# Wider stationary matrices for the block products of a scan: 128 columns with four blocks on the diagonal, placed by DMA

## Chip, cores and metric

One Trainium2 chip, 8 cores. Each core works on one of 8 batch elements (512 tokens of 128 features) and runs the same program; nothing is exchanged between cores. The metric is the device time in microseconds of the slowest core, the median of several executions.

## The reference

```python
# per batch element: x [512, 128], H = 8 heads of M = 16
h = layernorm(x) * (1 + ca) + sa
h1 = rmsnorm(h) * norm_w
v = h1 @ W_v.T                                    # [T, H, M]
gates = softmax((h1 @ W_a.T).reshape(T, H, M, M + 1))
a0, A = gates[..., 0], gates[..., 1:]             # [T, H, M], [T, H, M, M]
state_t = A_t @ state_{t-1} + a0_t * v_t          # 512 steps one after the other, per head
x = x + ga * (h + states.reshape(T, 128) @ W_out.T)
h = layernorm(x) * (1 + cb) + sb
x = x + gb * experts(h)     # router, 4 of 8 experts of 128 -> 2 x 256 -> 128, weighted sum
```

Everything is float32. The recurrence is the part that the change touches.

## The kernel before

**Layout.** The 128 partitions hold (head, row i). `gates` [128, 512, 17] holds for each token the row of A and, in column 0, a0*v. The 512 tokens are 8 parts h of 64 (`NPART`), a part 8 runs c of 8 tokens (`RUNS`, `RUN`).

**The scan in two stages.** Within a run, the 16x17 matrices of its tokens are multiplied up: level l (1 to 7) multiplies the matrix of token l by the product up to token l-1. A *unit* (h, l) does this for the 8 runs of part h at once. There are 56 units, in the order of the list `UNITS`; in `products` (lines 1217 to 1237) TensorE does a unit with 8 runs x 4 quadrants of 32 partitions (two heads each) = 32 float32 matmuls, each with a 32x32 stationary block from `turned` and 17 moving columns from `gates`; the profile shows two matmul records and two weight loads for one float32 matmul. The unit's result goes to PSUM (`step_bank`, two banks by turns). ScalarE copies it back to `gates` (line 447; level 7 to `whole`, lines 450 and 451), and POOL adds the token's input column (`add_inputs`, line 311), after which unit (h, l+1) may start. Ahead of a part's units, ScalarE writes its 16x16 matrices into 32x32 blocks with zeros beside them (`pads`, lines 439 and 440, tile `pad`), and VectorE transposes these blocks (`turn`, line 691, into `turned`, which has room for all 8 parts). Pads and turns are cut in two (`TURNS`): levels 1 to 3, then 4 to 7. The second stage is VectorE's: 64 runs one after the other, `scan_sum` (line 706) and `scan_turn` (line 713), then `fill_terms` and `fill_states` for the tokens between (lines 719 and 725), with `choose` on POOL.

**What stands around it.** First the two norms and the modulation (VectorE, ScalarE, POOL's inverse roots at lines 285 and 287; line 637 is the first VectorE step that needs the modulation); the logits of 4 groups of 128 tokens (TensorE lines 1182 and 1209, 18 matmuls of 128 moving columns each); softmax per part (`row_max`, `sub_max`, `gate_exp`, `row_sum`, `row_inverse`, `normalise`). After a group of 128 tokens is scanned: `project_y` (lines 1247, 1248), second norm, `turn_second_h`, `route` (line 1263, stationary 128x128, 8 moving columns), and for each of 8 experts `gate_up` (line 1281, 4 matmuls of 128 columns), `up_and_silu` on ScalarE, `clamp_up` and `hidden` on VectorE, `down` (line 1293, 2 matmuls) and `accumulate` on VectorE. Line 1302 (`modulation`) has a 128x128 stationary matrix and one moving column.

**Order.** Each engine's order is written out by hand in its block, with the units' places given by `products(a, b)` on TensorE, `steps_out(a, b)` on ScalarE and `adds(a, b)` on POOL, and semaphores between them. SP issues the loads at the start and the four stores at the end.

Of the kernel before, what the change touches and what calls it, by code (L numbers as in the profile page):

```python
# [8 lines left out]
ACT = mybir.ActivationFunctionType  # L9
AX_X = mybir.AxisListType.X  # L10

P = 128
NCORES = 8
D = 128
H = 8
M = 16
# [31 lines left out]
NPAD = 2  # L48
NB = 3


UNITS = [
# [27 lines left out]
def build_program(nc):  # L80
# [18 lines left out]
    with ExitStack() as ctx:  # L99
# [26 lines left out]
        g_abs = sb("g_abs", [P, 2, D])  # L126
        minus_half = sb("minus_half", [P, NCH])
        euler = sb("euler", [P, E])
        ident = cst[:, 0:P]
# [10 lines left out]
        sq_junk = sb("sq_junk", [P, D])  # L140
# [3 lines left out]
        hn = xh  # L144
        hnt = sb("hnt", [D, T])
# [8 lines left out]

        pad = sb("pad", [P, NPAD, RUNS, LEVELS, PAD])
        turned = sb("turned", [P, NPART, RUNS, LEVELS, PAD])
# [4 lines left out]
        terms = sb("terms", [P, RUNS, LEVELS, M1])  # L161
        prod = sb("prod", [P, WIDE])
# [21 lines left out]
        up = sb("up", [P, NB, KI * P])  # L184
        hid = sb("hid", [P, NB, KI * P])
# [48 lines left out]
        norm_ok, u_ok, pad_ok, turned_ok = sem("norm_ok"), sem("u_ok"), sem("pad_ok"), sem("turned_ok")  # L234
        step_ps, step_ok, step_u_ok = sem("step_ps"), sem("step_ok"), sem("step_u_ok")
# [17 lines left out]
        def _(sp):  # L253
# [24 lines left out]
        def _(pool):  # L278
            nc.gpsimd.memset(minus_half[:, :], -0.5).then_inc(pool_const, 1)
            nc.gpsimd.memset(euler[:, :], EULER).then_inc(pool_const, 1)  # L280
            nc.gpsimd.memset(states[:, :, :, 0:1], 1.0).then_inc(pool_const, 1)
            pool.wait_ge(pool_const, 3)
# [64 lines left out]
            adds(0, 1)  # L347
            inputs_u(1)
            adds(1, 6)
            inputs_u(2)  # L350
            adds(6, 11)
            inputs_u(3)
            adds(12, 15)
            inputs_u(4)
            adds(15, 19)
            adds(20, 26)
            inputs_u(5)
            adds(27, 28)
            inputs_u(6)
            choose(0)  # L360
            adds(28, 33)
            adds(34, 39)
            inputs_u(7)
            adds(39, 40)
            adds(41, 42)
            choose(1)
            adds(42, 47)
            second_rstd(0)
            choose(2)
            adds(48, 52)  # L370
            router_exp(0)
            choose(3)
            adds(53, 54)
            second_rstd(1)
            adds(54, 55)
            choose(4)
            router_exp(1)
            choose(5)
            second_rstd(2)
            choose(6)  # L380
# [6 lines left out]
        def _(act):  # L387
# [44 lines left out]
            def pads(h, part):  # L432

                act.wait_ge(norm_ok, h + 1)
                if h >= NPAD:
                    act.wait_ge(turned_ok, NT * (h - NPAD) + part + 1)
                lo, hi = TURNS[part]
                source = gates_of(h)[:, :, lo:hi, 1:M1]
                nc.scalar.activation(pad[:, h % NPAD, :, lo - 1:hi - 1, 0:M], source, ACT.Copy, scale=even).then_inc(pad_ok, 1)  # L439
                nc.scalar.activation(pad[:, h % NPAD, :, lo - 1:hi - 1, M:PAD], source, ACT.Copy, scale=odd).then_inc(pad_ok, 1)  # L440

# [60 lines left out]
            hn_out(0)  # L502
            squares(1)
# [5 lines left out]
            gate_up_bias()  # L509
            first_v_out()  # L510
            gate_exp(1)
            logits_out(1, 2, 5)
            pads(0, 0)
            pads(0, 1)
            logits_out(2, 0, 3)
            steps_out(0, 1)
            logits_out(2, 3, 5)
            pads(1, 0)
            steps_out(1, 2)
            pads(1, 1)  # L520
            gate_exp(2)
            steps_out(2, 3)
            logits_out(3, 0, 2)
            steps_out(3, 5)
            logits_out(3, 2, 3)
            steps_out(5, 6)
            gate_exp(3)
            steps_out(6, 7)
            pads(2, 0)
            steps_out(7, 8)  # L530
            pads(2, 1)
            gate_exp(4)
            steps_out(8, 9)
            logits_out(3, 3, 4)
            steps_out(9, 10)
            logits_out(3, 4, 5)
            steps_out(10, 13)
            pads(3, 0)
            steps_out(13, 14)
            pads(3, 1)  # L540
            steps_out(14, 16)
            pads(4, 0)
            steps_out(16, 17)
            pads(4, 1)
            steps_out(17, 21)
            gate_exp(5)
            steps_out(21, 23)
            gate_exp(6)
            steps_out(23, 28)
            pads(5, 0)  # L550
            steps_out(28, 29)
            pads(5, 1)
            steps_out(29, 30)
            pads(6, 0)
            steps_out(30, 31)
            pads(6, 1)
            steps_out(31, 32)
            gate_exp(7)
            steps_out(32, 39)
            pads(7, 0)  # L560
            steps_out(39, 40)
            pads(7, 1)
            steps_out(40, 50)
            second_h_out(0)
            steps_out(50, 52)
            up_and_silu(0, 0)
            up_and_silu(0, 1)
            steps_out(52, 54)
            combine_out(0)
            up_and_silu(0, 2)  # L570
            bias_out(0)
            up_and_silu(0, 3)
            up_and_silu(0, 4)
            steps_out(54, 55)
            second_h_out(1)
            up_and_silu(0, 5)
            up_and_silu(0, 6)
            up_and_silu(0, 7)
            steps_out(55, 56)
            combine_out(1)  # L580
            up_and_silu(1, 0)
            up_and_silu(1, 1)
            up_and_silu(1, 2)
            bias_out(1)
            up_and_silu(1, 3)
            up_and_silu(1, 4)
            up_and_silu(1, 5)
            second_h_out(2)
# [855 lines left out]
```

## Time and profile before

| | us |
|---|---|
| median of 3 runs (lowest, highest) | 210.84 (208.28, 212.74) |
| the profiled execution, slowest core | 209.2 |
| its span, first to last instruction (core 7) | 207.1 |
| spans of the 8 cores | 203.9 to 207.1 |

| engine | busy us | share |
|---|---|---|
| TensorE matmul | 140.3 | 68% |
| TensorE weight loads | 128.6 | 62% |
| VectorE | 143.9 | 70% |
| ScalarE | 98.2 | 47% |
| POOL | 49.2 | 24% |

Each busy time is the sum over the span of 207.1 us. PE is TensorE's matmuls, PEld its weight loads (which overlap them), DVE VectorE, ACT ScalarE, SPq the DMA-issuing queue of SyncE. The profile's clock row gives the TensorE clock that was granted, as a share of 2.4 GHz; it has two levels, 2.4 and 1.2 GHz.

### The profile page before, as it was taken

How to read it: one execution, taken by the hardware profiler on the slowest of the kernel's cores; microseconds unless marked ns; L12 is line 12 of the kernel's file. 1: busy time of each engine (PE TensorE's matmuls, PEld its weight loads, DVE VectorE, ACT ScalarE, POOL GpSimd, SP SyncE). 2: the span in 40 equal slices, each digit the busy share in tenths (PEclk: the TensorE clock that was granted, in tenths of full speed). 3: DMA queues.
4: the chain of work that ended last, by engine and by line, in shares of the span. 5: the costliest groups of instructions: out<-in, count | busy, mean ns of one | idle time of the engine just before them, and what ended most of it. 6: DMA issues, size and time to landing. Idle time of an engine off the chain costs nothing. (4 is left out here: it accounts for less than half of the span.)

```text
span 207.1 us, 9554 instructions; the slowest of 8 cores (203.9 to 207.1 us)
## 1 busy us (share of the span) xinstructions
PE 140.3 (68%) x4164; PEld 128.6 (62%) x4164; DVE 143.9 (70%) x457; ACT 98.2 (47%) x284; POOL 49.2 (24%) x115
## 2 busy tenths in 40 slices
PE   0297399759455345455346458799988599788993
PEld 0096299649345345355345456799977589676983
DVE  1347399999466727387706736756899889999665
ACT  2222868966255233356116112184555175636970
POOL 2320000442102002451001415350252126121300
PEclk9999969966655555555555555555999969999999
DMA  3998000000000000000000000000000000000000
GB/s 91 274 305 303 21 0 8 3 3 3 8 3 8 3 3 6 3 3 6 3 3 6 3 3 6 5 3 5 3 0 5 13 0 0 13 4 0 2 16 13
DMA packets 2937, 6.01 MB, mean 29 GB/s; under 512 B 968, under 2 KB 2128, under 8 KB 2640
## 3 DMA queue, kind: packets, MB, share of 16 engines
q1 hardware_dynamic: 2464, 5.34, 8.3%
q8 instruction: 33, 0.54, 1.1%
q10 hardware_dynamic: 432, 0.07, 0.2%
q14 instruction: 8, 0.07, 0.1%
HBM read 5.14 MB, written 0.26 MB: 26 GB/s over the span
## 5 line engine op out<-in xcount | busy, mean ns | idle before, releaser
L1235 PE MATMUL ps<-gates,turned 32*32 32x17 f32 x3584 | 52.5, 205 | 42.6 <-issue 39.6
L1235 PEld LDWEIGHTS ps<-gates,turned 32*32 32x32 f32 x3584 | 48.8, 143 | 46.9 <-issue 42.3
L1281 PE MATMUL ps<-h2t,gu_sb 128*128 128x128 f32 x256 | 38.4, 307 | 0.6 <-ACT sg L482 0.4
L447 ACT ACTIVATE gates<-ps 128x136 f32<-128x136 f32 x48 | 13.7, 286 | 50.0 <-PE ps L1235 50.0
L1281 PEld LDWEIGHTS ps<-h2t,gu_sb 128*128 128x128 f32 x256 | 35.2, 218 | 1.7 <-ACT sg L482 1.3
L311 POOL TENSOR_TENSOR gates<-gates,u_sb 128x8 f32<-128x8 f32 x48 | 14.0, 293 | 73.9 <-ACT gates L447 73.7
L691 DVE STREAM_TRANSPOSE turned<-pad 128x768 f32<-128x768 f32 (+1 forms) x16 | 17.5, 1103 | 17.5 <-ACT pad L440 17.5
L478 ACT ACTIVATE up<-ps,bgu 128x128 f32<-128x128 f32 x64 | 20.5, 381 | 17.1 <-DVE hid L803 9.8
L1293 PE MATMUL ps<-dn_sb,hid 128*128 128x128 f32 x128 | 20.1, 291 | 3.5 <-DVE hid L803 1.8
L482 ACT ACTIVATE sg<-ps,bgu 128x128 f32<-128x128 f32 x64 | 20.8, 394 | 0.0
L1293 PEld LDWEIGHTS ps<-dn_sb,hid 128*128 128x128 f32 x128 | 16.7, 196 | 5.7 <-DVE hid L803 3.2
L1209 PE MATMUL ps<-hnt,wl_sb 128*128 128x128 f32 x108 | 16.4, 316 | 5.0 <-issue 3.6
L706 DVE CUSTOM_DVE_ANT_0 prod<-whole,states,u_sb 128x34 f32<-128x34 f32 x64 | 16.6, 259 | 3.2 <-ACT whole L451 2.6
L1209 PEld LDWEIGHTS ps<-hnt,wl_sb 128*128 128x128 f32 x108 | 15.3, 227 | 5.3 <-issue 3.8
L677 DVE TENSOR_REDUCE z<-gates 128x64 f32<-128x1088 f32 x8 | 10.1, 1267 | 9.3 <-ACT gates L430 9.3
L803 DVE SCALAR_TENSOR_TENSOR hid<-sg,up 128x256 f32<-128x256 f32 x32 | 12.8, 406 | 1.2 <-PE ps L1293 1.0
L713 DVE STREAM_TRANSPOSE states<-yt 128x32 f32<-128x32 f32 x63 | 12.6, 200 | 0.5
L814 DVE SCALAR_TENSOR_TENSOR yacc<-ps,comb_a,yacc 128x128 f32<-128x128 f32 x32 | 10.9, 342 | 1.9 <-PE ps L1293 1.6
L794 DVE TENSOR_SCALAR up<-up 128x256 f32<-128x256 f32 x32 | 9.0, 287 | 2.9 <-ACT up L478 2.8
L321 POOL TENSOR_SCALAR picked<-states,cst_sb 128x136 f32<-128x136 f32 x8 | 6.3, 789 | 19.3 <-DVE states L713 19.3
L439 ACT ACTIVATE pad<-gates,cst_sb 128x384 f32<-128x384 f32 (+1 forms) x16 | 10.6, 662 | 0.6 <-DVE gates L685 0.6
L719 DVE TENSOR_TENSOR terms<-gates,chosen 128x952 f32<-128x952 f32 x8 | 9.1, 1141 | 2.3 <-POOL chosen L324 2.3
(100 smaller groups left out, 186.5 us busy)
## 6 DMA issues: line engine op xcount, KB each, us to landing
gu_sb<-gu SPq DMA_DIRECT2D x1, 2048.0 KB, 13.1
wl_sb<-wl SPq DMA_DIRECT2D x3, 384.0 KB, 6.8
dn_sb<-dn SPq DMA_DIRECT2D x1, 1024.0 KB
sg<-wmod SPq DMA_DIRECT2D x1, 256.0 KB, 8.1
out<-res SPq DMA_DIRECT2D x4, 64.0 KB, 1.6
x_sb<-x SPq DMA_DIRECT2D x1, 192.0 KB, 4.2
sg<-wmod SPq DMA_DIRECT2D x1, 128.0 KB, 3.6
cst_sb<-cst ACTq DMA_DIRECT2D x1, 65.0 KB, 4.0
```

The lines of the kernel that those rows point to most:

```text
L311: nc.gpsimd.tensor_tensor(g[:, :, l, 0], g[:, :, l, 0], u[:, :, l], ALU.add).then_inc(step_u_ok, 1)
L447: nc.scalar.activation(gates_of(h)[:, :, l, :], step_bank(k), ACT.Copy).then_inc(step_ok, 1)
L478: last = nc.scalar.activation(up[:, k % NB, q * P:(q + 1) * P], bank[:, (KI + q) * P:(KI + q + 1) * P], ACT.Identity, bias=bgu[:, e, KI + ...
L482: last = nc.scalar.activation(sg[:, k % NB, q * P:(q + 1) * P], bank[:, q * P:(q + 1) * P], ACT.Silu, bias=bgu[:, e, q:q + 1], scale=ALPHA)
L691: nc.vector.transpose(turned[:, h, :, lo - 1:hi - 1, :], pad[:, h % NPAD, :, lo - 1:hi - 1, :]).then_inc(turned_ok, 1)
L706: nc.vector.tensor_tensor_reduce(prod[:, :], whole[:, r, :, :].rearrange("p f k -> p (f k)"), states[:, r, :, :].rearrange("p f k -> p (f ...
L713: nc.vector.transpose(states[:, r + 1, :, 1:M1], run_end(r).broadcast_to([P, PAD])).then_inc(scan, 1)
L803: nc.vector.scalar_tensor_tensor(out=hid[:, k % NB, :], in0=sg[:, k % NB, :], scalar=SILU_LIMIT, in1=up[:, k % NB, :], op0=ALU.min, op1=AL ...
L1209: last = nc.tensor.matmul(bank[:, (j - lo) * P:(j - lo + 1) * P], wl[:, j, :], hnt[:, g * P:(g + 1) * P], start=True, stop=True)
L1235: last = nc.tensor.matmul(step_bank(k)[rows, c, :], turned[rows, h, c, l - 1, :], left_of[rows, c, l - 1, :], start=True, stop=True)
L1281: last = nc.tensor.matmul(bank[:, q * P:(q + 1) * P], gu[:, e, q * P:(q + 1) * P], h2t[:, m % 2, :], start=True, stop=True)
L1293: last = nc.tensor.matmul(dn_bank(k), hid[:, k % NB, q * P:(q + 1) * P], dn[:, e, q, :], start=(q == 0), stop=(q == KI - 1))
```

## The change

The stationary matrices of the units become 128 columns wide. A new tile `wide` holds them for two parts at a time (part h in buffer h % 2), zeroed once at the start (buffer 0 by POOL, buffer 1 by VectorE); SP copies the four quadrants' 32x32 blocks from `turned` onto the diagonal with four DMAs for each half of a part. A unit is then 8 matmuls over 128 partitions. `pad`, `turned` and `wide` have the level ahead of the run; `pad` has one buffer and `turned` two parts. To make room, `up` and `hid` lie over `wl`, `g_abs` over `xh` and `sq_junk` over `terms`. An exponential is run early (`warm_exp`). The list of units and the orders of all engines are new.

```diff
-NPAD = 2
+NPAD = 1
+BLOCK = 128
+NBLOCK = 2
 UNITS = [
-    (0, 1), (0, 2), (0, 3), (1, 1), (0, 4), (1, 2), (0, 5), (1, 3), (0, 6), (1, 4), (2, 1), (0, 7),
+    (0, 1), (0, 2), (0, 3), (1, 1), (0, 4), (1, 2), (0, 5), (1, 3), (0, 6), (1, 4), (0, 7), (1, 5),
+    (1, 6), (1, 7), (2, 1), (2, 2), (3, 1), (2, 3), (3, 2), (2, 4), (3, 3), (2, 5), (3, 4), (2, 6),
+    (4, 1), (2, 7), (3, 5), (4, 2), (3, 6), (4, 3), (3, 7), (4, 4), (4, 5), (5, 1), (4, 6), (5, 2),
+    (4, 7), (5, 3), (6, 1), (5, 4), (6, 2), (5, 5), (6, 3), (5, 6), (7, 1), (6, 4), (5, 7), (7, 2),
     (6, 5), (7, 3), (6, 6), (7, 4), (6, 7), (7, 5), (7, 6), (7, 7),
...
+        pad = sb("pad", [P, NPAD, LEVELS, RUNS, PAD])
+        turned = sb("turned", [P, 2, LEVELS, RUNS, PAD])
+        wide = sb("wide", [P, NBLOCK, LEVELS, RUNS, BLOCK])
+        up = wl[:, 0:6, :].rearrange("p (b q) t -> p b (q t)", b=NB)
+        hid = wl[:, 6:12, :].rearrange("p (b q) t -> p b (q t)", b=NB)
...
+            def spread(h, part):
+                lo, hi = TURNS[part]
+                sp.wait_ge(turned_ok, NT * h + part + 1)
+                if h == 0 and part == 0:
+                    sp.wait_ge(zero_ok, NBLOCK)
+                if h >= NBLOCK:
+                    sp.wait_ge(step_ps, UNIT_AT[h - NBLOCK, hi - 1] + 1)
+                for q in range(QUADS):
+                    rows, at = slice(q * PAD, (q + 1) * PAD), q * PAD % BLOCK
+                    sp.dma_start(wide[rows, h % NBLOCK, lo - 1:hi - 1, :, at:at + PAD],
+                                 turned[rows, h % 2, lo - 1:hi - 1, :, :]).then_inc(wide_ok[h % 2][part], 16)
+            for h in range(NPART):
+                for part in range(NT):
+                    spread(h, part)
...
+            for k in range(NBLOCK - 1):
+                nc.gpsimd.memset(wide[:, k, :, :, :], 0.0).then_inc(zero_ok, 1)
             pool.wait_ge(pool_const, 3)
...
+            act.wait_ge(pool_const, 2)
+            nc.scalar.activation(warm_exp[:, :], euler[:, 0:1], ACT.Exp)
             squares(1)
...
             nc.vector.memset(states[:, 0, :, 1:M1], 0.0).then_inc(dve_const, 1)
+            nc.vector.memset(wide[:, NBLOCK - 1, :, :, :], 0.0).then_inc(zero_ok, 1)
...
             def turn(h, part):
+                if h >= 2:
+                    dve.wait_ge(wide_ok[h % 2][part], 16 * QUADS * (h // 2))
...
             row_max(0)
+            sub_max(0)
             row_max(1)
-            sub_max(0)
+            row_sum(0)
             sub_max(1)
-            row_sum(0)
             row_inverse(0)
...
             def products(first, end):
-                            pe.wait_ge(turned_ok, NT * h + part + 1)
+                            pe.wait_ge(wide_ok[h % 2][part], 16 * QUADS * (h // 2 + 1))
...
-                        for q in range(QUADS):
-                            rows = slice(q * PAD, (q + 1) * PAD)
-                            last = nc.tensor.matmul(step_bank(k)[rows, c, :], turned[rows, h, c, l - 1, :],
+                        for q in range(P // BLOCK):
+                            rows = slice(q * BLOCK, (q + 1) * BLOCK)
+                            last = nc.tensor.matmul(step_bank(k)[rows, c, :], wide[rows, h % NBLOCK, l - 1, c, :],
                                                     left_of[rows, c, l - 1, :], start=True, stop=True)
...
-            logits(3, 0, 2)
-            products(2, 5)
+            logits(3, 0, 1)
+            products(2, 8)
+            logits(3, 1, 2)
+            products(8, 11)
             logits(3, 2, 3)
-            products(5, 8)
+            products(11, 12)
             logits(3, 3, 5)
-            products(8, 47)
+            products(12, 42)
             project_y(0)
-            products(47, 50)
+            products(42, 48)
             turn_second_h(0)
-            products(50, 51)
+            products(48, 49)
             route(0)
-            products(51, 52)
             gate_up(0, 0)
             gate_up(0, 1)
-            products(52, 54)
-            turn_combine(0)
             gate_up(0, 2)
-            down_bias(0)
             gate_up(0, 3)
             gate_up(0, 4)
-            project_y(1)
             down(0, 0)
             down(0, 1)
-            products(54, 55)
+            turn_combine(0)
             gate_up(0, 5)
-            turn_second_h(1)
             gate_up(0, 6)
-            route(1)
+            down_bias(0)
             gate_up(0, 7)
-            products(55, 56)
+            products(49, 50)
+            project_y(1)
             down(0, 2)
             down(0, 3)
+            products(50, 51)
+            down(0, 4)
+            products(51, 54)
...
```

VectorE's order interleaves the scan's runs with the experts' steps as before: in both kernels `clamp_up(0, 0)`, the first step of an expert, stands after run 27 to 30 of 64.

## Rows read from the trace of the kernel before

**Rows 1.** The page: span, TensorE's busy time, and the clock in 40 slices
```profile
span 207.1 us, 9554 instructions; the slowest of 8 cores (203.9 to 207.1 us)
...
PE 140.3 (68%) x4164; PEld 128.6 (62%) x4164; DVE 143.9 (70%) x457; ACT 98.2 (47%) x284; POOL 49.2 (24%) x115
...
PEclk9999969966655555555555555555999969999999
```

**Rows 2.** Groups by line: the units' matmuls (busy us, mean ns, idle before)
```profile
L1235 PE MATMUL ps<-gates,turned 32*32 32x17 f32 x3584 | 52.5, 205 | 42.6 <-issue 39.6 <-POOL gates L311 2.1 <-DVE turned L691 0.8
```

**Rows 3.** TensorE's timeline, 87 to 102 us (start us, us, idle before)
```profile
88.43 1.90 PE L1235 MATMUL ps<-gates,turned 32*32 32x17 f32 x127 [1.63 <-issue]
92.40 1.95 PE L1235 MATMUL ps<-gates,turned 32*32 32x17 f32 x127 [2.07 <-issue]
```

**Rows 4.** The page: DMA queues (packets, MB, share), and the stores' landing
```profile
q1 hardware_dynamic: 2464, 5.34, 8.3%
q8 instruction: 33, 0.54, 1.1%
q10 hardware_dynamic: 432, 0.07, 0.2%
...
out<-res SPq DMA_DIRECT2D x4, 64.0 KB, 1.6
```

**Rows 5.** TensorE's timeline, 151 to 155 us, one unit
```profile
150.82 0.73 PE L1235 MATMUL ps<-gates,turned 32*32 32x17 f32 x64
```

**Rows 6.** Windows: PE, PEld, DVE, ACT, POOL busy us (records), clock, DMA share, GB/s
```profile
33.00:43.00 10.00, 7.89 (x329) 7.09 (x318) 10.00 (x10) 8.29 (x19) 2.53 (x7) 1.00 0.01 3
...
133.20:207.10 73.90, 63.47 (x685) 57.56 (x677) 60.45 (x282) 41.08 (x147) 19.29 (x28) 0.89 0.02 5
```

**Rows 7.** Weight loads of 128x128 with few moving columns: timeline, and line 1263's durations (min/median/max)
```profile
18.30 0.41 PEld L1302 LDWEIGHTS ps<-c_bc,sg 128*128 128x128 f32 x3 [0.24 <-issue]
...
190.36 0.30 PEld L1263 LDWEIGHTS ps<-rw_sb,h2t 128*128 128x128 f32 x2
...
131.75 0.50 PEld L1263 LDWEIGHTS ps<-rw_sb,h2t 128*128 128x128 f32 x2
...
L1263 PEld LDWEIGHTS ps<-rw_sb,h2t x8: 186/192/333, 131.8 to 190.5; 128*128 128x128 f32 x8
```

**Rows 8.** TensorE's timeline: 16 gate-up records at full clock, and at half clock
```profile
172.92 1.95 PE L1281 MATMUL ps<-h2t,gu_sb 128*128 128x128 f32 x16
...
141.55 3.78 PE L1281 MATMUL ps<-h2t,gu_sb 128*128 128x128 f32 x16
```

**Rows 9.** Windows of 5 us, columns as in rows 6
```profile
125.00:130.00 5.00, 3.94 (x217) 3.41 (x217) 3.96 (x21) 1.69 (x5) 3.32 (x7) 0.50 0.01 3
...
140.00:145.00 5.00, 5.00 (x23) 4.55 (x22) 3.31 (x12) 2.47 (x9) 0.01 (x1) 0.50 0.02 5
```

**Rows 10.** Groups by line: the memsets (busy us, mean ns)
```profile
L281 POOL MEMSET states<- 128x130 f32 x1 | 0.3, 327 | 0.0
L764 DVE MEMSET top<- 128x4 f32 x4 | 0.2, 62 | 0.0
L280 POOL MEMSET euler<- 128x8 f32 x1 | 0.1, 104 | 0.0
L615 DVE MEMSET states<- 128x32 f32 x1 | 0.1, 85 | 0.8 <-PEq L1440 0.8
```

**Rows 11.** Timeline of all engines, 0 to 27 us
```profile
7.10 0.29 DVE L637 SCALAR_TENSOR_TENSOR res<-mod,xh 128x128 f32<-128x128 f32 x1
...
22.92 1.28 ACT L430 ACT_TABLE_LOAD   x1
```

**Rows 12.** SyncE's timeline: one DMA issue
```profile
1.63 0.42 SPq L256 DMA_DIRECT2D x_sb<-x  x1
```

**Rows 13.** Timeline of all engines, 104.5 to 106.2 us: ScalarE's copy and POOL's add
```profile
105.55 0.28 ACT L447 ACTIVATE gates<-ps 128x136 f32<-128x136 f32 x1 [0.57 <-PE ps L1235]
105.91 0.22 POOL L311 TENSOR_TENSOR gates<-gates,u_sb 128x8 f32<-128x8 f32 x1 [0.64 <-ACT gates L447]
```

More of the change, by code:

```diff
@@ L234, in build_program @@
         norm_ok, u_ok, pad_ok, turned_ok = sem("norm_ok"), sem("u_ok"), sem("pad_ok"), sem("turned_ok")
+        zero_ok = sem("zero_ok")
+        wide_ok = [[sem(f"wide_ok{k}{part}") for part in range(NT)] for k in range(2)]
         step_ps, step_ok, step_u_ok = sem("step_ps"), sem("step_ok"), sem("step_u_ok")
@@ L880, in _ @@
             normalise(3)
-            scan_sum(0)
-            row_max(6)
-            scan_turn(0)
-            turn(3, 0)
-            scan_sum(1)
-            normalise(4)
-            turn(3, 1)
-            scan_turn(1)
+            scan_sum(1)
+            turn(2, 1)
+            scan_turn(1)
+            turn(3, 0)
+            scan_sum(2)
+            normalise(4)
+            scan_turn(2)
+            turn(3, 1)
+            scan_sum(3)
+            row_max(6)
+            scan_turn(3)
@@ L903, in _ @@
             row_inverse(6)
-            scan_sum(5)
+            scan_turn(7)
+            fill_terms(0)
+            scan_sum(8)
             normalise(5)
-            scan_turn(5)
-            normalise(6)
-            scan_sum(6)
-            turn(5, 0)
-            scan_turn(6)
+            scan_turn(8)
+            fill_states(0)
+            scan_sum(9)
+            turn(5, 0)
+            scan_turn(9)
+            normalise(6)
+            scan_sum(10)
+            turn(5, 1)
+            scan_turn(10)
@@ L1043, in _ @@
+            scan_turn(50)
+            clamp_up(1, 3)
+            scan_sum(51)
+            hidden(1,3)
+            scan_turn(51)
+            accumulate(1, 2)
+            scan_sum(52)
+            clamp_up(1, 4)
+            scan_turn(52)
+            accumulate(1, 3)
+            scan_sum(53)
+            hidden(1,4)
+            scan_turn(53)
             gated_out(2)
-            scan_turn(50)
+            scan_sum(54)
             new_residual(2)
-            scan_sum(51)
+            scan_turn(54)
@@ L1372, in _ @@
             down(1, 5)
+            down(1, 6)
             gate_up(2, 3)
-            down(1, 6)
+            turn_combine(2)
+            gate_up(2, 4)
+            down_bias(2)
             down(1, 7)
-            gate_up(2, 4)
             down(2, 0)
@@ L1379, in _ @@
             gate_up(2, 6)
-            turn_combine(2)
+            project_y(3)
             down(2, 1)
-            down_bias(2)
+            down(2, 2)
             gate_up(2, 7)
-            project_y(3)
-            down(2, 2)
             down(2, 3)
             down(2, 4)
+            turn_second_h(3)
             down(2, 5)
-            turn_second_h(3)
             down(2, 6)
@@ L1393, in _ @@
             gate_up(3, 1)
+            down(2, 7)
             gate_up(3, 2)
@@ L1397, in _ @@
             gate_up(3, 4)
-            down(2, 7)
             down(3, 0)
+            down(3, 1)
+            down_bias(3)
             gate_up(3, 5)
-            down_bias(3)
-            down(3, 1)
             gate_up(3, 6)
```

463 lines of the change are left out of this document (224 added, 239 removed), and 3 rows, old and new, of the table UNITS.

## The prediction

> **What bounds the kernel now.** I read the page's head, its busy rows and its clock row first, then the groups by line, then a table of windows, then TensorE's timeline. The busy rows name no single engine: TensorE has 68% of 207.1 us [rows 1] and VectorE 70% (table above). The clock row is the odd one: TensorE runs at the full level (2.4 GHz) at both ends and at the half level (1.2 GHz) from about 55 to 145 us [rows 1]. That is the stretch in which it does little else but the units of line 1235. By line these are 3584 matmul records, 52.5 us busy, and 42.6 us of idle time ahead of them, of which 39.6 us is "issue", time in which the engine waited for nothing that the profile shows [rows 2]. A unit is 64 such records (8 runs x 4 quadrants x 2 records for one float32 matmul), so there are 56 units.
>
> The timeline says what "issue" is. Bursts of 127 records start at 88.43 and 92.40 us, 3.97 us apart, each 1.9 us long, with 2.07 us of issue between them [rows 3]; the pattern goes on. 127 matmul records and as many weight loads are about 254 instructions. The whole TensorE program has 4164 of each, 8328 [rows 1], and the queue of kind "instruction" carried 33 packets [rows 4]: 252 instructions a packet. So one burst is one fetched block of instructions, and from about 43 to 133 us the units go at the pace of instruction fetch: 2 units per 3.97 us, 1.98 us each, whatever TensorE could do. Inside a burst 127 records take 1.9 us, so a unit itself costs about 0.85 us at half clock; 64 records took 0.73 us at the full one [rows 5].
>
> After the units come the experts: 133.2 to 207.1 us, TensorE busy 63.5 of 73.9 us at a mean clock of 0.89 [rows 6]. There TensorE is the bound, with short waits for VectorE.
>
> **The change, part by part.** *Fewer, wider matmuls.* A unit falls from 64 records to 16 (8 matmuls x 2), each with a stationary matrix of 128 columns and still 17 moving columns. The program loses 56 x 48 x 2 = 5376 of its 8328 instructions; 2952 are 12 blocks instead of 33, so a block holds 8 units' instructions and the fetch, at 3.97 us a block, no longer paces anything (0.5 us a unit). What is late next is TensorE itself. What does one 128x128 weight load with hardly anything to stream cost? Line 1302 is that case with one moving column: three weight loads in 0.41 us; with the last one's own 0.19 off, their starts are 0.11 us apart, at full clock. Line 1263, 8 columns, gives two in 0.30 us, 0.11 apart again [rows 7]. The loads, not the columns, set the pitch. For the half clock there is the longest series, 16 records with 128 moving columns: 3.78 us at half clock against 1.95 at full, 1.94 times as long [rows 8]. With 0.111 at full clock that is 0.215 each. So the new unit is
>
> - 16 x 0.111 = 1.78 us at full clock,
> - 16 x 0.215 = 3.44 us at half clock,
>
> against 1.98 us now. The low end for the half clock comes from line 1263 there: two loads in 0.50 us, the longest 0.333, starts 0.167 apart, 2.67 us a unit [rows 7]. I take 0.215, from the longest series; both stay for the range.
>
> *Which clock?* This decides. The units of now, when alone, ran at 0.50, from 55 us on without a break [rows 1], and even at 125 to 130 us, where TensorE was busy 3.94 of 5 us, as busy as in many an expert stretch [rows 9]. It rose after 140 to 145 us, which held gate-up matmuls of 128 moving columns back to back [rows 9]. Before it fell, from 33 to 43 us, units were mixed with logits matmuls, and it read 1.00 [rows 6]. The new unit is in this like the old one: 17 moving columns a matmul, and no other work around it; what fills its time are weight loads. I take the half clock for the stretches of units alone (units 12 to 47 of the order), and the full one among experts.
>
> *The start.* VectorE's first work is now a memset of 7168 elements a partition, POOL's a memset of as many ahead of its first inverse root. VectorE: 128x4 took 0.062 and 128x32 0.085 us, 0.82 ns an element, 5.9 us. POOL: 8 elements 0.104, 130 (strided) 0.327, 1.83 ns each, 13.1 us [rows 10]. Each engine's price is the other's other end; VectorE I take at 7, POOL between the two. Now line 637, the first that needs both the statistics and the modulation, starts at 7.10 us [rows 11]. With VectorE free at 8 us, c_bc, the modulation matmul and its copy put line 637 at about 11 (+4); with POOL free only at 14.2 us, xh comes at 15 and line 637 at 15.6 (+8.5). I take +6. Given back: one table load (1.28 us) moves out of the way of the first exponentials, and sub_max(0) and row_sum(0) stand one 1.25 us operation earlier: -2.3 us [rows 11]. I cost the warm-up exponential at nothing, since ScalarE waits there.
>
> *Placing by DMA.* Between turn and the unit there are now four DMAs from SP. An issue takes 0.42 us [rows 12], 1.7 for four; a part has 3 x 8 x 32 x 4 = 3072 pieces of 128 B (4096 for the second), which at the 15 ns a packet of queue 10 (0.2% of 16 x 207.1 us over 432 packets) and 16 engines is 2.9 (3.8) us, mostly beside the issues; landing 1.6 us, as the stores [rows 4]. About 3.9 us, between 3.3 and 6. It is on the path once, ahead of unit 0: 32.6 + 6 - 2.3 + 3.9 = 40 us. Later the wait is covered: (4,4) is the tightest, its blocks may go once (2,7) has run and five units lie between, 17 us at half clock. The wait for wide_ok has all later matmuls queued behind it, so without that cover it costs its whole length. SP has nothing else but the stores, far later; ACT's and POOL's order is unchanged in kind. The aliased tiles (up and hid over wl) cost nothing: the last logits lie 30 units ahead.
>
> *The sum.* Units 0 to 48: 49 x 3.44 = 168.6 us. Logits (48 records), project_y, transpose and route among them, 55 x 0.215 = 11.8. Two units of one part in succession without cover occur four times; each waits for ACT and POOL: 0.36 us from ACT's start to POOL's [rows 13], about as much to TensorE and some 0.1 ahead, 0.8, together 3. Some of the first 13 units lie among logits at full clock, -7. In all 176; the first gate-up starts at 40 + 176 = 216 us. From there now 73.9 us [rows 6]. To this come seven units instead of four, 12.5 - 3.5 = +9; some of these at half clock, +3; of the 10.4 us in which TensorE is idle there, 5 absorb part of it; and the stretch at half clock (to 145 us) is shorter, -3. That is 78. The end is at 216 + 78 = 294 us; the profiled execution took 2.1 us more than its span (209.2 against 207.1, table above), so **296 us**. The 209.2 lies 0.8% under the median of 210.84.
>
> **Rivals.**
> *A. Weight loads hold the clock up.* TensorE never pauses in a run of units, and the clock stays at the full level. For: now it pauses 2 us of every 4, which it would not then; no stretch of now shows weight loads alone. Against: the 0.50 at 125 to 130 us [rows 9], with short pauses and much work. Its time: unit 0 at 40; 56 x 1.78 = 99.7; 476 other records x 0.111 = 52.8; idle 14 (the 10.4 of the tail and the four waits); 206.5, so 209 us, from 203 to 215: not slower, the whole gain eaten by weight loads of 1.78 us against 1.98 and by the start. It decides if the clock reads 1.00 between 60 and 180 us. The Trainium skill ("TensorE: Matmul & The Clock Gate", section "Why this matters for your kernels") tells authors to avoid drops by leaving no long pause between bursts of matmuls. By that rule the new kernel is this rival, 209; the trace so far shows pauses of 2 us only, and the half clock all the same.
> *B. The clock is up in part*, or the load's pitch at half clock is the 0.167 of line 1263: 839 x 0.167 + 3 = 143 instead of 176, so 263 us; 235 to 275.
> *C. Placing sets the pace.* Pieces of 128 B could cost up to the 0.112 us of the mean packet of queue 1 (8.3% of 16 x 207.1 us over 2464) [rows 4]: 57344 / 16 x 0.112 = 401 us of every DMA engine, and the end near 450. Against: those packets have 2.2 KB, queue 10's 0.16 KB. If a part took 20 us, the 14 later placings would add about 3 us each, 338 us.
> *D. It doesn't do what it says*: the fetch still paces the units. At 12 blocks it can't.
>
> **From this to the numbers.** Half clock through the units: 0.78, 296 us, 278 to 310. B: 0.08. A: 0.11, split 0.05 under and 0.06 within 2% (its 203 to 215 around 209 to 211). C: 0.03. The range 250 to 310 takes in the pitch's low end, most of B and either start; A and C stay out. Slower by over 2% 0.86, within 2% 0.08 (A and a little of B), faster 0.06; 2% is about what a measurement of this kernel can tell from no change.
>
> **What would show it.** Matmul records of units down to 896; idle ahead of them no longer "issue" in 2 us pieces; unit pitch 3.4 us with the clock at 0.5 from about 50 to past 200 us; weight loads back to back (PEld near 100% there); first unit near 40 us; 12 or 13 instruction packets; TensorE's busy share up, VectorE's down to about half. Clock 1.00 with a pitch of 1.8 makes A right and me wrong; TensorE idle ahead of units with the releaser DMA means C.

## The result, and the profile after

The changed kernel takes 313.32 us (median of 4 executions, 312.08 to 314.59) against 210.76 us for the kernel before, a ratio of 1.487 (95% interval 1.475 to 1.498). The forecast was slower, 296 us, with a range to 310; the time lies 3 us above that range. Medians are over all executions; ratios and their intervals leave out those in which one die lagged behind the other at a lower clock, or which took over 1.5% more than the fastest of their kernel. The profiled execution took 314.59 us, its slowest core 312.5. The page of core 3:

```profile
span 312.5 us, 4272 instructions; the slowest of 8 cores (302.1 to 312.5 us)
...
PE 277.0 (89%) x1476; PEld 270.3 (86%) x1476; DVE 150.5 (48%) x458; ACT 101.1 (32%) x285; POOL 51.7 (17%) x116
...
PEclk9998677555555555555555555555875559859999
...
q1 hardware_dynamic: 60832, 12.68, 20.0%
q8 instruction: 12, 0.20, 0.3%
...
L1275 PEld LDWEIGHTS ps<-gates,wide 128*128 128x128 f32 x896 | 185.6, 322 | 5.1 <-DMA wide<-turned 2.5
L1275 PE MATMUL ps<-gates,wide 128*128 128x17 f32 x896 | 185.2, 365 | 4.5 <-DMA wide<-turned 2.3
...
wide<-turned SPq DMA_DIRECT2D x32, 128.0 KB, 2.7
wide<-turned SPq DMA_DIRECT2D x32, 96.0 KB, 2.3
```

Against [rows 1, 2, 4]: 1476 matmul records for 4164 and as many weight loads, 5376 instructions fewer, 12 packets of instructions for 33, and the 39.6 us of "issue" ahead of the units are gone. In their place the units' matmuls, a quarter as many, are busy for 185.2 us where they were for 52.5. The engine hardly waits any more and needs longer for the same products. The clock row reads 5 from slice 8 to slice 28, that is from about 55 to 219 us, and again later. Windows of core 3 (columns as in [rows 6]) show what a unit costs there:

```profile
50.00:60.00 10.00, 10.00 (x50) 10.00 (x49) 3.34 (x4) 0.87 (x3) 0.86 (x3) 0.50 0.01 2
...
217.90:312.50 94.60, 82.74 (x530) 78.23 (x530) 61.54 (x284) 42.31 (x150) 20.57 (x31) 0.79 0.01 4
```

At the clock 0.50 matmuls and weight loads are both busy without a gap, and some 50 records fill 10 us (a window also counts those that reach over its edges). The timeline further down has three units in 10.26 us, 0.214 us a record and 3.42 a unit. The second line is the stretch behind the first gate-up, the counterpart of the second line in [rows 6]: 94.6 us where it was 73.9.

The start, in the timeline of all engines (start us, us; what ended the idle time in brackets):

```profile
0.96 6.13 POOL L308 MEMSET wide<- 128x7168 f32 x1
2.33 6.03 DVE L643 MEMSET wide<- 128x7168 f32 x1 [1.44 <-issue]
10.57 0.29 DVE L665 SCALAR_TENSOR_TENSOR res<-mod,xh 128x128 f32<-128x128 f32 x1 [0.44 <-ACT mod L423]
...
33.34 0.92 DVE L721 STREAM_TRANSPOSE turned<-pad 128x768 f32<-128x768 f32 x1
34.29 12.31 SPq L288 DMA_DIRECT2D wide<-turned  x15
41.18 1.96 PE L1275 MATMUL ps<-gates,wide 128*128 128x17 f32 x16 [2.34 <-DMA wide<-turned]
```

Both memsets take 6.0 to 6.1 us, about 0.85 ns an element. Line 665, which was 637, starts 3.5 us later than in [rows 11], and the first unit stands at 41.2 us. Between the end of the turn and that unit lie 6.9 us of placing: SP needs 12.31 us for 15 issues, 0.82 each, twice the 0.42 of [rows 12].

### The profile page after: what moved, and what is told of

Read it like the earlier page. It is cut to its first block and busy times, and to the rows that moved or that the text cites. A ratio compares the mean times of both kernels' runs of the same rounds, so it can differ in the third digit from the quotient of the medians.

```text
span 312.5 us, 4272 instructions; the slowest of 8 cores (302.1 to 312.5 us)
## 1 busy us (share of the span) xinstructions
PE 277.0 (89%) x1476; PEld 270.3 (86%) x1476; DVE 150.5 (48%) x458; ACT 101.1 (32%) x285; POOL 51.7 (17%) x116
## 5 line engine op out<-in xcount | busy, mean ns | idle before, releaser
L1275 PEld LDWEIGHTS ps<-gates,wide 128*128 128x128 f32 x896 | 185.6, 322 | 5.1 <-DMA wide<-turned 2.5
L1275 PE MATMUL ps<-gates,wide 128*128 128x17 f32 x896 | 185.2, 365 | 4.5 <-DMA wide<-turned 2.3
L1249 PE MATMUL ps<-hnt,wl_sb 128*128 128x128 f32 x108 | 20.5, 366 | 7.0 <-issue 5.6
L505 ACT ACTIVATE wl_sb<-ps,bgu 128x128 f32<-128x128 f32 x64 | 20.5, 380 | 16.2 <-PE ps L1321 11.3
L1249 PEld LDWEIGHTS ps<-hnt,wl_sb 128*128 128x128 f32 x108 | 19.1, 273 | 7.2 <-issue 5.8
L1333 PE MATMUL ps<-dn_sb,wl_sb 128*128 128x128 f32 x128 | 22.2, 310 | 2.1 <-DVE wl_sb L833 1.6
L1333 PEld LDWEIGHTS ps<-dn_sb,wl_sb 128*128 128x128 f32 x128 | 18.9, 216 | 4.2 <-DVE wl_sb L833 3.3
L833 DVE SCALAR_TENSOR_TENSOR wl_sb<-sg,wl_sb 128x256 f32<-128x256 f32 x32 | 13.7, 430 | 2.1 <-ACT sg L509 1.5
L466 ACT ACTIVATE pad<-gates,cst_sb 128x384 f32<-128x384 f32 (+1 forms) x16 | 10.8, 674 | 0.5 <-DVE gates L713 0.5
L467 ACT ACTIVATE pad<-gates,cst_sb 128x384 f32<-128x384 f32 (+1 forms) x16 | 10.8, 673 | 0.0
L447 ACT ACTIVATE gates<-ps 128x512 f32<-128x512 f32 (+1 forms) x15 | 8.8, 607 | 5.4 <-PE ps L1249 5.4
```

The costliest lines, as they stand in the source:

```text
L505: last = nc.scalar.activation(up[:, k % NB, q * P:(q + 1) * P], bank[:, (KI + q) * P:(KI + q + 1) * P], ACT.Identity, bias=bgu[:, e, KI + ...
L833: nc.vector.scalar_tensor_tensor(out=hid[:, k % NB, :], in0=sg[:, k % NB, :], scalar=SILU_LIMIT, in1=up[:, k % NB, :], op0=ALU.min, op1=AL ...
L1249: last = nc.tensor.matmul(bank[:, (j - lo) * P:(j - lo + 1) * P], wl[:, j, :], hnt[:, g * P:(g + 1) * P], start=True, stop=True)
L1275: last = nc.tensor.matmul(step_bank(k)[rows, c, :], wide[rows, h % NBLOCK, l - 1, c, :], left_of[rows, c, l - 1, :], start=True, stop=True)
L1333: last = nc.tensor.matmul(dn_bank(k), hid[:, k % NB, q * P:(q + 1) * P], dn[:, e, q, :], start=(q == 0), stop=(q == KI - 1))
```

## The experiments

Four theories stood at the outset. (1) Units with 17 moving columns run at the lower level of the clock, however busy the weight loads keep TensorE, and each load then takes twice as long. (2) The loss is in the new orders of the engines. (3) It is in placing and memsets. (4) The wide loads are slow at either level. The kernels ran in three groups on three chips (e1 to e4, e5 to e8, e9 to e12), each group with the kernel before beside it on its chip; across groups only ratios are compared. For the phases I use two instants of each core, the first unit and the first gate-up; "middle" is the time between them, "tail" all that is behind.

**Stream more columns against the same weights** (e1). Each unit's matmul streams its 17 columns seven times into columns of the bank that are free or are overwritten by the next run's result. Products and outputs are the same.

```diff
-   last = nc.tensor.matmul(step_bank(k)[rows, c, :], wide[rows, h % NBLOCK, l - 1, c, :],
-                           left_of[rows, c, l - 1, :], start=True, stop=True)
+   last = nc.tensor.matmul(step_wide(k, c, n)[rows], wide[rows, h % NBLOCK, l - 1, c, :],
+                           left_of[rows, c, l - 1, :].unsqueeze(1).broadcast_to([rows.stop - rows.start, n, M1]),
+                           start=True, stop=True)
   (n = REPEAT = 7; step_wide gives n * M1 columns of the bank from c * M1 on)
```

> The changed kernel, but each of a unit's matmuls streams its 17 moving columns seven times over (119 columns); the copies land in PSUM columns that the next run's matmul overwrites or that nobody reads. Same weight loads, same orders, same DMAs. Theory 1 (the half clock makes the unit 3.4 us): among matmuls of about 128 moving columns the clock read 1.00, so it will read 1.00 through the units; the pitch of the records falls from 0.213 to 0.111 us, a unit to about 1.8 us, the first gate-up from 218 to about 145 us, the end to 210 to 225 us. Theory 2 (a weight load out of the new tile is slow for a reason of its own, its layout or the DMA writes into it): more columns can only add, 313 us or above, the pitch stays at 0.213.

The profiled execution took 221.84 us. The page and a window of core 5:

```profile
PEclk9999966999999999999999999999999985988888
...
L1282 PE MATMUL ps<-gates,wide 128*128 128x119 f32 x896 | 103.3, 274 | 4.5 <-DMA wide<-turned 2.4
```
```profile
50.00:60.00 10.00, 10.00 (x92) 10.00 (x91) 4.93 (x6) 3.98 (x8) 1.79 (x6) 1.00 0.01 2
```

92 records in 10 us for 50 before: seven times the columns, and 82 us less of TensorE's time. The streamed columns are free, since the load sets the pace, and at the clock 1.00 a unit's records follow each other at about 0.11 us (10 us / 92, a little more for the edges). The middle is 96.7 us on all eight cores, 175.5 to 180.8 in the changed kernel. That settles theory 1 against 4, and against the layout of the new tile. In four other executions (244.7 to 247.5 us) two to four of the cores ran at a mean clock of 0.82 to 0.84 and took 242.6 to 245.4 us, the rest as here. So 221.84 stands alone and isn't a time to count on; the slower executions are still 66 us under the changed kernel.

**The same, only for the seven units behind the first gate-up** (e2, and e6 beside a second run of the changed kernel, e5).

```diff
+   n = REPEAT if k >= 49 else 1
```

> As e1, but the repetition stands only in the last seven units (49 to 55), those that lie among the experts; units 0 to 48 as in the changed kernel. Theory 1 (my term for the stretch behind the first gate-up was too small because these units drag the clock down around them): that stretch falls from 94.6 to about 78 us, the total to 295 to 299 us. Theory 2 (the stretch is longer because the new order makes TensorE wait for VectorE's scan): within 3 us of 313.

304.98 us, ratio 1.471 (1.464 to 1.478): more than expected, and the tail is 80.8 to 83.1 us where 78 was expected.

> The changed kernel once more, beside e6 and e7 on one chip, since e2 could only be set against it across two chips by the ratio to the kernel before (1.471 against 1.487). Every theory: 1.48 to 1.50 times the kernel before; its spans and the length of the stretch behind the first gate-up (87.7 to 94.7 us over the cores of the first profile) are the measure for e6.

> The kernel of e2 on the same chip as e5. The stretch behind the first gate-up was 80.8 to 83.1 us over the cores of e2. If the last seven units at half clock are one part of what my sum lacked, e6 is 6 to 10 us under e5; if e2's shorter stretch was the chip's, under 3 us.

e5 took 312.62 us (1.503, 1.491 to 1.515), e6 305.37 us (1.465, 1.456 to 1.475): 7.3 us less. Tails: 87.9 to 90.2 us in e5, 80.9 to 82.2 in e6. The tail of core 5 of e6, in all and its units alone (the columns of the second end with PE, PEld, DVE, POOL, clock):

```profile
221.80:303.10 81.30, 69.91 (x530) 65.38 (x530) 61.57 (x284) 42.01 (x150) 20.77 (x31) 0.92 0.02 5
...
221.80:303.10 81.30, 13.49 (x112) 12.90 (x112) 0.00 (x0) 0.00 (x0) 0.92 0.02 5
```

With the clock kept up the seven units take 13.5 us, and the tail is still 7.4 us longer than the 73.9 of before. On all eight cores of e5 the units in the tail take 17.2 to 18.4 us and TensorE's other work 59.3 to 61.1; in e6 it is 13.5 and 56.0 to 57.3. So about half of the gain is in the units themselves and half in the work among them.

**Narrower blocks with everything else as in the change** (e3, e4): same orders, same placing by DMA. The tile `wide` shrinks with the width, and with it the two memsets: 1.65 and 1.55 us in e3, 3.15 and 3.04 in e4.

```diff
-BLOCK = 128
+BLOCK = 32      (e3)
+BLOCK = 64      (e4)
```

> The changed kernel with BLOCK = 32: the same orders, the same DMAs from turned, the same two buffers, but 32 narrow matmuls a unit as before the change. The memsets shrink to a quarter. Theory 1 (the width of the stationary matrix is the whole loss): units at the pace of instruction fetch again, 1.98 us each; start +1.5 for the memsets, +3.9 for the placing, -2.3 for the earlier exponential; 209 + 3 to 8 = 212 to 220 us, 33 instruction packets. Theory 2 (orders and placing carry a good part of the loss): 235 us or more.

> The changed kernel with BLOCK = 64: two matmuls of 64x64 for each run, 32 matmul records a unit. If the loads of different row halves go beside each other, as those of the four quadrants do, a pair takes half the 0.213 us of a 128-wide load at half clock, a unit 1.7 us, and the instruction blocks (1.0 us a unit) do not bind: 200 to 210 us, faster than the kernel before. If the halves' loads go one after the other, a unit is 3.4 us as in the changed kernel: about 305 us.

e3: 218.89 us, 1.059 (1.055 to 1.063), as expected; "issue" is back. e4: 223.08 us, 1.077 (1.071 to 1.083), where a gain was expected. From the page of e3, then of e4, then a run of units in e4's timeline:

```profile
q8 instruction: 33, 0.54, 1.1%
...
L1275 PE MATMUL ps<-gates,wide 32*32 32x17 f32 x3584 | 53.8, 206 | 41.1 <-issue 35.5
```
```profile
q8 instruction: 19, 0.31, 0.7%
...
L1275 PE MATMUL ps<-gates,wide 64*64 64x17 f32 x1792 | 94.3, 259 | 5.4 <-POOL gates L338 3.7
```
```profile
85.74 10.51 PE L1275 MATMUL ps<-gates,wide 64*64 64x17 f32 x194
```

Records of 64 columns lie (10.51 − 0.26) / 193 = 0.053 us apart at half clock, though each lasts 0.26: the row halves overlap. A unit of 32 records is 1.70 us, half the 3.42 of the wide form. Why it gains nothing over 32-wide blocks: there the units go at the fetch's 1.98 us and the logits lie in its gaps, 49 x 1.98 = 97 us, the middle of e3 (94.4 to 97.1). In e4 TensorE itself is the bound, so its other work adds up: 49 x 1.70 = 83.3, 11.8 for the rest and some 4 of waits make 99, the middle of six of its cores (99.2 to 100.6; the other two 93.3 and 93.6). That sum I had not made.

**The new orders alone** (e8): 32-wide matmuls read `turned` directly (room for 8 parts again); no `wide`, no placing, no memsets of it.

```diff
-BLOCK = 128
+BLOCK = 32
-        wide = sb("wide", [P, NBLOCK, LEVELS, RUNS, BLOCK])
-   (spread, the two memsets and the waits on wide_ok)
-   pe.wait_ge(wide_ok[h % 2][part], 16 * QUADS * (h // 2 + 1))
+   pe.wait_ge(turned_ok, NT * h + part + 1)
```

> The new orders and nothing else: BLOCK = 32, matmuls read turned directly (eight parts of it), no wide, no placing DMAs, no memsets of it. e3, with placing, was 1.059 times the kernel before. If placing and memsets are what e3 pays, this is 1.00 to 1.02 (207 to 211 us); if the new orders are, it stays at 1.04 to 1.06 (215 to 219 us). I expect the middle: 4 to 5 us less than e3 for the first placing and the memsets, 1.035, and the rest the orders'.

215.23 us, 1.032 (1.024 to 1.040), as expected. First unit at 33.2 to 35.9 us, middle 92.8 to 95.3, tail 80.6 to 84.4 against 71.0 to 74.6 before: with 32 columns the orders take some 6 us out of the middle, which has 49 units instead of 52 (3 x 1.98 = 5.9), and put some 10 into the tail.

**The memsets later** (e7, e9). Both by POOL, behind its first inverse roots; in e9 POOL also waits until VectorE has written the normalised input.

```diff
-            for k in range(NBLOCK - 1):
-                nc.gpsimd.memset(wide[:, k, :, :, :], 0.0).then_inc(zero_ok, 1)
...
             first_rms(1)
+            pool.wait_ge(hn_ok, NCH)      (e9 only)
+            for k in range(NBLOCK):
+                nc.gpsimd.memset(wide[:, k, :, :, :], 0.0).then_inc(zero_ok, 1)
...
-            nc.vector.memset(wide[:, NBLOCK - 1, :, :, :], 0.0).then_inc(zero_ok, 1)
```

> The changed kernel with both memsets of wide on POOL behind its second pair of inverse roots, where it idles for 13 us. Theory: they cost the start 3.5 us (line 665 at 10.57 us against 7.10 for its counterpart), so 3 to 4 us under e5. Rival: the start is hidden behind the wait for the first placing anyway, within 1 us of e5; or POOL is not done in time and it is slower.

> As e7, but POOL waits for VectorE's tensor_scalar steps of the first rms norm (hn_ok) before it starts the two memsets. e7 was 11 us slower than e5, and its timeline shows three of VectorE's 128x128 tensor_scalar steps taking 12.33 us in all beside 12.08 us of POOL memsets. If a POOL memset holds up this kind of VectorE step and not the reduces and tensor_tensor steps that follow it, those now run at their old length, the first unit comes at about 37 us instead of 40.7, and the time is 3 to 4 us under that of the changed kernel (ratio to before about 1.48 where e5 had 1.503). If it holds up every VectorE step, the reduces stretch, and it is as slow as e7 (1.55).

e7: 323.9 us, 1.556 (1.546 to 1.565), 11 us more than e5 where 3 to 4 less was expected. The timeline of core 5 of e7, then of core 4 of e9:

```profile
15.58 12.08 POOL L371 MEMSET wide<- 128x7168 f32 x2
15.67 12.33 DVE L673 TENSOR_SCALAR xh<-hh,rms 128x128 f32<-128x128 f32 x3 [2.56 <-POOL rms L312]
```
```profile
15.13 0.68 DVE L674 TENSOR_SCALAR xh<-hh,rms 128x128 f32<-128x128 f32 x3 [2.56 <-POOL rms L312]
15.88 12.09 POOL L372 MEMSET wide<- 128x7168 f32 x2 [0.78 <-DVE xh L674]
18.39 1.29 DVE L700 TENSOR_TENSOR gates<-ps,nmax 128x1088 f32<-128x1088 f32 x1
```

Three small VectorE operations of 0.68 us take 12.33 when POOL's memsets have begun 0.09 us earlier. The Trainium skill ("SBUF — State Buffer", section "🔬 SBUF: two separate sides") describes this: VectorE and GpSimd share a pair of ports, and a GpSimd instruction and a VectorE one of certain kinds shut each other out of it, each for its whole length. This case's trace agrees, 12.33 for 0.68 us, and line 700, which reads PSUM, passes unhindered in 1.29 us beside the memset. With the wait ahead of it (e9) it takes 309.17 us, ratio 1.471 (1.457 to 1.485) against 1.503 on another chip, and the first unit comes at 34.7 to 37.1 us against 38.9 to 41.8 in e5: 4.4 us gained at the start, as expected.

**Does the clock matter to the kernel before?** (e10). Its own 32x32 matmuls with each unit's columns streamed five times.

```diff
+   last = nc.tensor.matmul(step_wide(k, c, 5)[rows], turned[rows, h, c, l - 1, :], ...
```

> The kernel before, each narrow matmul streaming its 17 columns five times over, nothing else changed. Theory (instruction fetch sets the pace of the units there): clock 1.00 through the units, bursts of 127 records still 3.97 us apart, 33 instruction packets; only the experts' first 12 us gain, total 0.97 to 0.99 of the kernel before. Rival 1 (the half clock set the pace after all): bursts closer together, 0.90 or less. Rival 2 (a block is fetched only once the last one has been used up): bursts further apart where the repeated columns lengthen them, 1.00 or more.

212.43 us, 1.018 (1.013 to 1.024), where 0.97 to 0.99 was expected. Timeline and window of core 7:

```profile
84.55 2.55 PE L1241 MATMUL ps<-gates,turned 32*32 32x85 f32 x127 [0.93 <-issue]
88.42 2.54 PE L1241 MATMUL ps<-gates,turned 32*32 32x85 f32 x127 [1.32 <-issue]
92.44 2.55 PE L1241 MATMUL ps<-gates,turned 32*32 32x85 f32 x127 [1.48 <-issue]
```
```profile
80.00:100.00 20.00, 12.72 (x635) 11.74 (x635) 14.36 (x31) 8.79 (x21) 6.31 (x15) 1.00 0.02 4
```

On core 7 the clock is now 1.00 in the stretch of units, the bursts are 2.55 us long instead of 1.9, and they start 3.9 to 4.0 us apart as in [rows 3]; 635 records in 20 us, as many as before the edit. The middle is as long as it was (99.7 to 103.9 us; 99.2 to 102.6 in the kernel before). The blocks' pace depends neither on the clock nor on the work in them. The gain that was expected in the tail hardly came: at the full clock it is 70.1 to 72.6 us on six cores, where it was 71.0 to 74.6. Cores 0 and 1 read 0.81 in the units, and core 1 took 210.3 us where the six took 203.2 to 205.9; in eight of the ten executions the slowest core is one with a mean clock of 0.84 to 0.85. So there was little to gain in the tail, and mostly the cores at the lower clock set the time.

**Fewer columns, and 64-wide blocks with the clock helped** (e11: 128 wide, four times the columns; e12: 64 wide, three times; both with the memsets of e9).

> The changed kernel with the columns streamed four times (68 a matmul) and the memsets as in e9. e1 had seven times, 119 columns, and ran at 221.8 us in one execution and at 245 to 247 in the others, with two or four cores at a mean clock of 0.82 to 0.84. Theory: 68 columns are enough for 1.00 in the units (pitch 0.111) and, as the array streams little more than half as much, draw less, so the lower clock comes seldom or never: 216 to 220 us in nearly all executions. Rival: 68 columns don't hold the clock, pitch 0.213, about 300 us; or the lower clock comes as in e1.

> Candidate for a version faster than both: BLOCK = 64, columns streamed three times (51), memsets as in e9. e4 showed 192 records in 10 us at half clock, 0.052 each, 1.67 us a unit. At full clock 0.84 us a unit, 1 us by instruction blocks. TensorE is then no longer the bound in the units; VectorE's order and the waits of POOL for ScalarE are. First gate-up at 100 to 115 us instead of 132, behind it 75 to 82 us: 180 to 197 us, 0.87 to 0.95 of the kernel before. Rival: the chain copy, add, next unit binds at the pace that e4 had, 215 us or more.

e11: 283.82 us, 1.348 (1.335 to 1.362), far from the 216 to 220 expected. Core 3, then core 0, from 80 to 90 us:

```profile
80.00:90.00 10.00, 10.00 (x92) 10.00 (x92) 3.91 (x10) 3.72 (x8) 2.65 (x8) 1.00 0.09 15
```
```profile
80.00:90.00 10.00, 10.00 (x49) 10.00 (x48) 3.15 (x6) 0.62 (x4) 0.66 (x3) 0.50 0.18 32
```

Same program, same shapes: core 3 held 1.00 to the end of its units and took 214.0 us; core 0 fell between 70 and 80 us, never rose before the experts, and took 276.0. Why one core keeps it with 68 columns and another doesn't is open.

e12: 200.05 us, 0.950 (0.940 to 0.960), 3 us above the times expected, the ratio at the edge. It is the only version that beats the kernel before. Cores 2 and 0, 90 to 110 us, and the units' row of core 0's page:

```profile
90.00:110.00 20.00, 17.75 (x461) 16.64 (x457) 16.68 (x68) 9.43 (x26) 9.68 (x24) 1.00 0.53 91
```
```profile
90.00:110.00 20.00, 17.95 (x394) 17.61 (x396) 14.63 (x50) 6.90 (x17) 5.52 (x18) 0.65 0.56 93
```
```profile
L1282 PE MATMUL ps<-gates,wide 64*64 64x51 f32 x1792 | 70.5, 247 | 10.8 <-DMA wide<-turned 6.4
```

Core 2 (mean clock 0.926) is through in 184.4 us, core 0 (0.783) in 197.7. On core 0 the windows often read 0.81, as from 40 to 60 us and from 110 to 150 us. The Trainium skill ("TensorE: Matmul & The Clock Gate", section "Seeing it yourself") names a peak-current limiter that takes a whole die to 13/16 of the clock. The 0.81 agrees with that, the whole die does not: from 40 to 60 us, where core 0 read 0.81, cores 2 and 3 of the same die read 1.00. Shorter units also uncover the later placings: the waits for them, 2.3 us in the changed kernel and all ahead of the first unit, are 6.4 us here.

## Why the prediction was right in kind and short in size

Taken in its own order:

*What bounds the kernel now.* The fetch, at 3.97 us for two units: shown. e10 raised the clock and left the pace; e3 and e8 (33 packets) show "issue" ahead of the units, e4 and the change (19, 12) don't.

*Fewer, wider matmuls.* 896 records, 12 packets, 0.215 us a record predicted at half clock and 0.214 measured; 0.111 at full and about 0.11 measured (e1). Right. The low end of 0.167 showed nowhere.

*Which clock?* Half from about 50 us to the first gate-up: right, the term that decides. The width, with the larger memsets that go with it, brings e3's 1.059 to e5's 1.503, and keeping the clock up took 91 us off again in one execution (e1 against e5, on two chips). Rival A fell: TensorE was busy 10.00 of 10 us at 0.50. The rule behind it, that leaving no long pause between bursts of matmuls avoids drops (the Trainium skill, "TensorE: Matmul & The Clock Gate", section "🎯 Why this matters for your kernels"), is not enough by that row, where TensorE had no pause at all. What brought the clock back here was more streaming per load. That a pause does bring it down as well shows further below, at 275 us.

*The start.* +6 - 2.3 predicted; line 665 came 3.5 us late, not 6. I had POOL's memset between 5.9 and 13.1 us; it was 6.1.

*Placing by DMA.* 3.9 us predicted ahead of unit 0, 6.9 on the slowest core, outside the 3.3 to 6 given. SP's issues take 0.82 us, not 0.42. This error and the one on the start cancel, which is luck: first unit at 40 predicted, 38.4 to 41.4 measured. Later placings are covered, as said: the 2.3 us of waits for DMA in the L1275 row above are those ahead of the first unit.

*The sum, to the first gate-up.* 216 predicted, 214.4 to 220.0 measured, 217.9 on the slowest core.

*The sum, behind it: this is the step that failed.* "To this come seven units instead of four, 12.5 - 3.5 = +9; some of these at half clock, +3; of the 10.4 us in which TensorE is idle there, 5 absorb part of it; and the stretch at half clock (to 145 us) is shorter, -3. That is 78." It was 94.7 on the slowest core and 87.7 to 90.4 on the other seven. Of the miss of 18.6 us in the profiled execution (314.59 for 296), 16.7 are here and 1.9 ahead. The units alone, in the stretch of [rows 6] before and in its counterpart after (PE busy, clock, DMA share, GB/s):

```profile
133.20:207.10 73.90, 3.49 (x268) 0.89 0.02 5
```
```profile
217.90:312.50 94.60, 20.95 (x112) 0.79 0.01 4
```

3.49 for the old units was as I put it. The new ones take 20.95, not 15.5: TensorE's timeline shows that most ran at half clock again, which the first experts had just raised:

```profile
228.89 1.86 PE L1275 MATMUL ps<-gates,wide 128*128 128x17 f32 x16
...
233.01 3.44 PE L1275 MATMUL ps<-gates,wide 128*128 128x17 f32 x16
...
237.28 10.26 PE L1275 MATMUL ps<-gates,wide 128*128 128x17 f32 x48
...
248.48 3.44 PE L1275 MATMUL ps<-gates,wide 128*128 128x17 f32 x16
...
252.18 5.47 PE L1321 MATMUL ps<-h2t,gu_sb 128*128 128x128 f32 x24
...
275.02 0.47 PE L1296 MATMUL ps<-cst_sb,go 128*128 128x128 f32 x1 [4.29 <-DVE go L778]
```

Five units one after the other took 3.4 us each, and then 24 gate-up records ran at half clock as well. In the terms of the sum, the miss of 16.7 us is made of three:

- *"+9" and "+3"*, 12 us for the units: measured 20.95 − 3.49 = 17.5, so 5.5 too few. At the full clock the seven units take 13.5 us (e1, e6), so "+9" should have been +10, and the half clock costs 7.5 and not 3.
- *"5 absorb part of it"*: measured 94.6 − 82.7 = 11.9 us of idle time against 10.4, so +1.5 and not −5.
- *"−3" for a shorter stretch at half clock*: TensorE's other work in the tail is 61.8 us against 60.0, so +1.8 and not −3. The 256 gate-up records are busy 38.66 us, and were 38.35.

So 73.9 + 17.5 + 1.5 + 1.8 = 94.7. On core 4, one of the other seven, the units take 17.6 us, the other work 61.2, idle time 11.3, and the tail is 90.2; what the slowest core has on top is nearly all in its units (3.3 of 4.5 us).

*Which of this is the half clock.* In e6, where these seven units keep the clock up, the tail shown above (on another chip than the 73.9) is 81.3 = 73.9 + 10.0 (units) − 3.6 (other work) + 1.0 (idle). The "−3" does come there: it hangs on the units not being at half clock. With them at half clock it is gone, and the units cost more; together this is the 7.3 us between e5 and e6.

*Why idle time absorbed nothing.* Some pauses of before did go: the "issue" of 2.3 us is 0.2 in the changed kernel, and the waits for `accumulate` fell from 1.3 to 0.3. But a new one came, the 4.29 us of line 1296 above, ahead of the third group's experts. It stands on every core of every run with the new orders (4.2 to 4.3 us), e8 with its narrow matmuls among them; in the kernel before the same place waits 0.2 us. The orders say why, though no run moves it: `second_norm(2)` stood at run 52 of VectorE's scan and stands at run 56 behind `fill_terms(6)`, and TensorE has three `down` between `project_y(2)` and `turn_second_h(2)`, with all its later work queued behind. Nor is it over with the pause. Core 3 of the changed kernel, in windows of 5 us:

```profile
265.00:270.00 5.00, 3.77 (x28) 3.15 (x26) 5.00 (x27) 2.85 (x11) 0.00 (x0) 1.00 0.00 0
270.00:275.00 5.00, 0.71 (x4) 0.52 (x4) 3.48 (x18) 1.14 (x4) 3.47 (x5) 0.69 0.00 0
275.00:280.00 5.00, 4.43 (x19) 4.13 (x20) 4.46 (x27) 1.60 (x5) 1.64 (x1) 0.50 0.00 0
```

The clock was full ahead of the pause and is at half behind it: 24 gate-up records from 276.50 us on take 5.47 us, where 24 at the full clock take 2.94 (from 302.65 us). So the new pause costs 4.3 us and another 2.5, and this is part of why the other work got no shorter.

For comparison, the tail of e8's core 3, its units alone, and the row of that wait there:

```profile
129.90:214.30 84.40, 72.13 (x866) 66.95 (x866) 61.75 (x284) 42.75 (x149) 20.74 (x31) 0.77 0.02 5
...
129.90:214.30 84.40, 6.14 (x448) 5.43 (x448) 0.00 (x0) 0.77 0.02 5
...
L1274 PE MATMUL ps<-cst_sb,go 128*128 128x128 f32 x4 | 1.8, 444 | 4.2 <-DVE go L756 4.2
```

e8's tails (80.6 to 84.4) are as long as e6's, but not from the same parts: its units are busy only 5.6 to 6.2 us, the other work 59.7 to 66.0 and idle time 11.8 to 15.9, with fetch waits of some 3 us in it. So the tail is 7 to 10 us longer in the new orders both with 32 columns and with 128 at the full clock, and the like amount doesn't say that the cause is one and the same. What the orders would cost with neither fetch waits nor wide units stays open.

How the whole loss divides, by ratios to the kernel before (e8, e3 and e5, each beside it; e3 on another chip than the other two): new orders 0.032, placing with its small memsets and waits 0.027, width with the rest of the memsets 0.444. The first two are each uncertain by about 0.01.

## What to carry to other kernels

Before merging small matmuls into wide ones, work out the new pace of the weight loads at both levels of the clock, and then ask at which one they will run: here a quarter of the instructions cost 3.5 times TensorE's time. Where loads set the pace, streamed columns are free, and more of them brought the clock back here; but one core's success doesn't promise eight, and the cores that then fall to 0.81 set the time. When a slow unit moves into a later stretch, count it there in full, at the clock that it brings with it. And before idle time is let to absorb any of it, read the new orders for pauses that they add: here old pauses went and one of 4.3 us came.

## What the runs showed of the hardware that was not expected

- Instruction fetch: a burst of 127 matmuls and their loads every 3.9 to 4.0 us, at clock 0.50 with 17 columns and at 1.00 with 85.
- 64-wide matmuls on the two row halves overlap: 0.053 us apart for durations of 0.26 us.
- A memset of POOL and a VectorE tensor_scalar from SBUF exclude each other: 12.33 us for 0.68. In the changed kernel POOL's and VectorE's own memsets ran beside each other, 6.13 and 6.03 us.
- With 68 columns a load the same program kept the full clock on core 3 and lost it on core 0 (214.0 and 276.0 us).
- The clock of 0.81 came on two cores of a die while the other two read 1.00 (e12, cores 0 and 2, 40 to 60 us; e10, cores 0 and 1).
- An issue of SP that places 128-byte pieces takes 0.82 us, against 0.42 for a plain load.
